# A fused state-space and deformable-convolution block: the overflow check leaves VectorE for ScalarE, and one convolution tap leaves TensorE for VectorE

### Which function is being tuned?

```python
dw = conv(om_in, dw_w, pad 1, one 3x3 filter per channel) + dw_b     # "depthwise", 9 taps
om = (omf @ om_w.T + om_b)[..., :G * P * 3]                          # omf is dw turned: 216 numbers per pixel
offset = om[..., :2 * P];  mask = om[..., 2 * P:3 * P]
...
acc = corner(y0, x0, wy0 * wx0) + corner(y0, x1, wy0 * wx1) + corner(y1, x0, wy1 * wx0) + corner(y1, x1, wy1 * wx1)
out = einsum('nglpc,nglp->nglc', acc, m);  out = out @ op_w.T + op_b
return x + out
```

### What was edited?

`NTAP` goes from 3 to 2: TensorE does taps 0 and 1, and VectorE does taps 2 to 8, three in the first half-step of a group of four rows and four in the second. The minimum over 1-|x| on VectorE goes away; ScalarE instead runs one more activation, relu(|x| - 1), summed over its elements into one number per chunk, and the branch is taken if any of these sums is above zero. The lists of all five engines are new; SyncE also counts up a semaphore after some of its waits.

```diff
-NTAP = 3
+NTAP = 2
-POOL_AHEAD = 1
-SP_AHEAD = 3
+POOL_AHEAD = 0
+SP_AHEAD = 4
...
                 nc.scalar.activation(dst[1], src, ACT.Abs).then_inc(act_own, 1)
                 nc.scalar.activation(dst[0], src, ACT.Relu, scale=-1.0)
                 nc.scalar.activation(dst[2], src, ACT.Relu)
-                act.wait_ge(act_own, n)
+                act.wait_ge(act_own, 2 * n - 1)
+                nc.scalar.activation(spare[:, :, :], dst[1], ACT.Relu, bias=minus_one, accum_out=over[:, bass.ds(NCH * t + c, 1)]).then_inc(act_own, 1)
+                act.wait_ge(act_own, 2 * n)
                 nc.scalar.activation(dst[1], dst[1], ACT.Relu, scale=-1.0, bias=one).then_inc(hat_ready, 1)
...
-                q, ky = divmod(i, 2)
-                ky += 1
+                q, part = divmod(i, 2)
...
-                for kx in range(3):
-                    k = 3 * ky + kx
+                for k in ((2, 3, 4), (5, 6, 7, 8))[part]:
+                    ky, kx = divmod(k, 3)
                     src = z[:, QR * q + ky:QR * q + ky + QR, kx:kx + W]
...
                 dve.wait_ge(hat_ready, NCH * t + c + 1)
                 h = hat[:, c % 2]
-                low = lows[:, bass.ds(NCH * t + c, 1), :].rearrange("p a r -> p (a r)")
-                own.did(nc.vector.tensor_reduce(low, h[:, :, 1].rearrange("p r a n -> p r (a n)"), axis=AX.X, op=ALU.min))
-                own.wait()
...
 SyncE:
-            ORDER = [(load_weights, 1, 1), (load_values, 1, 1), (write_values, 2, 1), (store, 2, 0), (load_values, 2, 1),
-                     (load_turned, 0, 3), (load, 0, 2), (write_values, 3, 1), (load_values, 3, 1), (load_values, 4, 1), (load_values, 5, 1),
-                     (load_values, 6, 1), (write_values, 0, 2), (load_values, 7, 1), (write_values, 1, 2), (load_values, 0, 2),
-                     (store, 3, 0), (store, 0, 1), (load_weights, 0, 2), (store, 1, 1)]
+            ORDER = [(write_values, 0, 2), (load_values, 7, 1), (write_values, 1, 2), (load_values, 0, 2), (load_values, 1, 2),
+                     (store, 3, 0), (store, 0, 1), (load_weights, 0, 2), (store, 1, 1), (load_weights, 1, 2), (write_values, 2, 2),
+                     (load_values, 2, 2), (write_values, 3, 2), (load_values, 3, 2), (load, 0, 3), (load_turned, 0, 4), (load_values, 4, 2),
+                     (store, 2, 1), (load_values, 5, 2), (load_values, 6, 2)]
```

More of the change, by code:

```diff
@@ L155, in deform_block @@
         op_t = sb("op_t", [128, C])
-        eps = sb("eps", [128, 3])
+        eps = sb("eps", [128, 4])
         three = sb("three", [3 * BC, BC], BF16)
@@ L179, in deform_block @@
         hat = sb("hat", [128, 2, CR, 3, 2, P9 * G])
-        lows = sb("lows", [128, NT * NCH, CR])
+        over = sb("over", [128, NT * NCH])
+        spare = sb("spare", [128, CR, 2 * P9 * G])
         T = sb("T", [128, 2, CR, 3, P9, 3 * G])
@@ L371, in load_turned @@
                 wait(sp, dw_ready, NQ * t)
+                sp.sem_inc(v_asked, 1)
                 sp.dma_start(z[:, :, 1:1 + H], xz[bass.ds(t, 1)].rearrange("a p r w -> (a p) r w")).then_inc(z_in, 16)
@@ L564, in _ @@
             PER = NCH * (3 + 5)
-            ORDER = [(window, 5, 0), (shift, 1, 0), (window, 6, 0), (window, 7, 0), (shift, 2, 0), (window, 0, 1), (window, 1, 1),
-                     (shift, 3, 0), (window, 2, 1), (window, 3, 1), (window, 4, 1), (shift, 0, 1)]
+            ORDER = [(window, 0, 0), (window, 1, 0), (window, 2, 0), (window, 3, 0), (shift, 0, 0), (window, 4, 0), (shift, 1, 0),
+                     (window, 5, 0), (window, 6, 0), (window, 7, 0), (shift, 2, 0), (shift, 3, 0)]
             def band(t, own):
@@ L602, in _ @@
         def _(act):
-            one, den_eps, gn_eps = eps[:, 1:2], eps[:, 2:3], eps[:, 0:1]
+            one, den_eps, gn_eps, minus_one = eps[:, 1:2], eps[:, 2:3], eps[:, 0:1], eps[:, 3:4]
             act.wait_ge(prep, 4)
@@ L765, in _ @@
             act.wait_ge(tab_ready, 1)
[L767 to L771, removed]
+            ORDER = [(weights_t, 6, 1), (evict, 6, 0), (evict, 7, 0), (weights_t, 7, 1), (load_lower, 0, 1), (load_lower, 1, 1),
+                     (load_lower, 2, 1), (load_lower, 3, 1), (hats, 2, 2), (residual, 0, 1), (evict, 0, 1), (evict, 1, 1), (hats, 3, 2),
+                     (weights_t, 0, 2), (hats, 4, 2), (evict, 2, 1), (weights_t, 1, 2), (hats, 5, 2), (turned, 0, 3), (evict, 3, 1),
+                     (weights_t, 2, 2), (hats, 6, 2), (turned, 1, 3), (evict, 4, 1), (turned, 2, 3), (weights_t, 3, 2), (hats, 7, 2),
+                     (turned, 3, 3), (weights_t, 4, 2), (hats, 0, 3), (weights_t, 5, 2), (evict, 5, 1), (hats, 1, 3)]
             def band(t):
@@ L917, in project @@
                 mm.then_inc(proj_ready, 1)
[L920 to L925, removed]
+            ORDER = [(apply, 5, 0), (offsets, 7, 1), (values, 1, 1), (project, 1, 0), (transposed, 4, 1), (taps, 1, 2), (offsets, 0, 2),
+                     (offsets, 1, 2), (transposed, 5, 1), (apply, 6, 0), (transposed, 6, 1), (apply, 7, 0), (transposed, 7, 1),
+                     (taps, 2, 2), (values, 2, 1), (project, 2, 0), (project, 3, 0), (offsets, 2, 2), (taps, 3, 2), (transposed, 0, 2),
+                     (values, 3, 1), (offsets, 3, 2), (offsets, 4, 2), (apply, 0, 1), (apply, 1, 1), (apply, 2, 1), (project, 0, 1),
+                     (transposed, 1, 2), (offsets, 5, 2), (apply, 3, 1), (transposed, 2, 2), (apply, 4, 1), (offsets, 6, 2), (values, 0, 2),
+                     (taps, 0, 3), (transposed, 3, 2)]
             def band(t):
@@ L957, in _ @@
         def _(dve):
-            for i, (ap, value) in enumerate(((eps[:, 0:1], GN_EPS), (eps[:, 1:2], 1.0), (eps[:, 2:3], DEN_EPS), (lows[:, :, :].rearrange("p n r -> p (n r)"), 1.0))):
+            for i, (ap, value) in enumerate(((eps[:, 0:1], GN_EPS), (eps[:, 1:2], 1.0), (eps[:, 2:3], DEN_EPS), (eps[:, 3:4], -1.0))):
                 nc.vector.memset(ap, value).then_inc(prep, 1)
@@ L1223, in depthwise @@
             def depthwise(t, i, own):
-                q, ky = divmod(i, 2)
-                ky += 1
+                q, part = divmod(i, 2)
                 dst = dwb[:, (q % 2) * QR:(q % 2 + 1) * QR, :]
                 acc = acc_ps.rearrange("p (r w) -> p r w", w=W)
-                if ky == 1:
+                if part == 0:
                     dve.wait_ge(taps_ready, NQ * t + q + 1)
-                for kx in range(3):
-                    k = 3 * ky + kx
+                for k in ((2, 3, 4), (5, 6, 7, 8))[part]:
+                    ky, kx = divmod(k, 3)
                     src = z[:, QR * q + ky:QR * q + ky + QR, kx:kx + W]
@@ L1278, in _ @@
             dve.wait_ge(prep, 6)
[L1279 to L1286, removed]
+            PER = NQ * (P9 - NTAP - 1)
+            ORDER = [(products, 6, 1), (scale, 2, 1), (masked, 7, 1), (bias, 1, 1), (products, 7, 1), (columns, 0, 3), (depthwise, 2, 2),
+                     (depthwise, 3, 2), (scale, 3, 1), (masked, 0, 2), (masked, 1, 2), (products, 0, 2), (final, 1, 0), (depthwise, 4, 2),
+                     (final, 2, 0), (depthwise, 5, 2), (bias, 2, 1), (final, 3, 0), (products, 1, 2), (masked, 2, 2), (bias, 3, 1),
+                     (depthwise, 6, 2), (products, 2, 2), (depthwise, 7, 2), (masked, 3, 2), (products, 3, 2), (masked, 4, 2),
+                     (scale, 0, 2), (products, 4, 2), (masked, 5, 2), (products, 5, 2), (scale, 1, 2), (final, 0, 1), (bias, 0, 2),
+                     (depthwise, 0, 3), (masked, 6, 2), (depthwise, 1, 3)]
             def band(t, own):
@@ L1304, in _ @@
             dve.wait_ge(vec_own, PER * NT)
-            nc.vector.tensor_reduce(flag[:, 0:1], lows[:, :, :].rearrange("p n r -> p (n r)"), axis=AX.X, op=ALU.min).then_inc(flag_mm, 1)
+            dve.wait_ge(hat_ready, NCH * NT)
+            nc.vector.tensor_reduce(flag[:, 0:1], over[:, :], axis=AX.X, op=ALU.max).then_inc(flag_mm, 1)
             dve.wait_ge(flag_mm, 2)
-            nc.vector.tensor_reduce(flag[0:1, 1:2], bank[0][0:1, 0:128], axis=AX.X, op=ALU.min).then_inc(flag_mm, 1)
+            nc.vector.tensor_reduce(flag[0:1, 1:2], bank[0][0:1, 0:128], axis=AX.X, op=ALU.max).then_inc(flag_mm, 1)
             dve.wait_ge(flag_mm, 3)
-            nc.vector.tensor_scalar(flagi[:, :], flag[0:1, 1:2], 0.0, None, ALU.is_le).then_inc(flag_ready, 1)
+            nc.vector.tensor_scalar(flagi[:, :], flag[0:1, 1:2], 0.0, None, ALU.is_gt).then_inc(flag_ready, 1)
             with dve.If(offset_reached_one(dve) > 0):
```

### What does the profiler show before the change?

How to read it: one execution, slowest core, us unless ns; L and a number is a source line. 1 busy time by engine, 2 the same in 40 slices (tenths; PEclk the granted TensorE clock), 3 DMA queues, 4 the chain that set the end, 5 groups by cost and what they waited for, 6 DMA issues and landing times.

```text
span 3025.7 us, 68461 instructions
## 1 busy us (share of the span) xinstructions
PE 2248.7 (74%) x21747; PEld 1340.8 (44%) x21747; DVE 2491.7 (82%) x3457; ACT 1494.5 (49%) x2938; POOL 1666.0 (55%) x2681
## 2 busy tenths in 40 slices
PE   0156565453656468899889988998999889889997
PEld 0011112121111135666566656666665666566665
DVE  9897989998969778788778877888788878778883
ACT  0164644444545234555555555555555555455553
POOL 0064653332838546666566656665666666666653
PEclk9956667777655579999999999999999999999999
DMA  9301023330000017766765566667657766775676
GB/s 353 113 0 41 0 106 125 114 108 0 0 25 0 0 40 168 192 174 164 179 192 164 162 179 190 169 174 184 194 154 185 198 171 156 186 194 164 171 185 182
DMA packets 310280, 412.68 MB, mean 136 GB/s; under 512 B 29508, under 2 KB 244040, under 8 KB 297928
## 3 DMA queue, kind: packets, MB, share of 16 engines
q1 hardware_dynamic: 236488, 378.33, 41.8%
q10 hardware_dynamic: 73728, 33.59, 6.6%
HBM read 267.88 MB, written 76.81 MB: 114 GB/s over the span
## 4 chain that ended last, share of the span: by engine, by line
DVE 25%; PE 25%; DMA 14%; issue 14%; POOL 9%; SPq 7%; ACT 3%; DVEq 1%; POOLq 0%; ACTq 0%
PE strip L873 8%; DMA z<-in_xz 6%; DMA out<-ob 6%; DVE strip L1237 5%; POOL O L510 5%; PE strip L916 5%; PE strip L905 5%; SPq L391 4%; POOL WT L503 3%; DVE WT L1133 3%; DVE T L1261 3%; DVE WT L1127 3%; DVE V L966 3%; PE bank L892 2%; DMA V<-values 2%
## 5 line engine op out<-in xcount | busy, mean ns | idle before, releaser
L1237 DVE SCALAR_TENSOR_TENSOR strip<-z,dw,strip 128x512 f32<-128x512 f32 x640 | 483.0, 755 | 143.2 <-PE strip L873 128.0
L905 PE MATMUL strip<-A,V 120*32 120x64 f32 x16384 | 533.4, 299 | 60.3 <-DMA V<-values 47.6
L905 PEld LDWEIGHTS strip<-A,V 120*32 120x32 f32 x16384 | 471.1, 128 | 107.3 <-ACT O L763 43.5
L1261 DVE TENSOR_TENSOR T<-hat 128x648 f32<-128x648 f32 x512 | 494.1, 1005 | 15.0 <-POOL Wb L555 11.4
L534 POOL TENSOR_TENSOR T<-T 128x144 f32<-128x144 f32 x256 | 145.8, 569 | 568.5 <-DVE T L1261 568.5
L873 PE MATMUL strip<-z,dwd 128*128 128x512 f32 x768 | 373.8, 624 | 33.3 <-ACT z L743 20.3
L503 POOL TENSOR_TENSOR WT<-V,A 128x512 f32<-128x512 f32 x128 | 177.1, 1385 | 367.0 <-DVE V L1079 367.0
L708 ACT ACTIVATE hat<-omb 128x288 f32<-128x288 f32 x256 | 102.9, 402 | 516.6 <-issue 196.9
L916 PE MATMUL strip<-O,op 128*128 128x512 f32 x512 | 269.6, 653 | 54.1 <-DVE ob L1276 54.1
L743 ACT ACTIVATE z<-z,zab 128x128 f32<-128x128 f32 x576 | 235.0, 488 | 143.2 <-DMA z<-in_xz 134.7
L832 PE MATMUL bank<-O,cst 128*128 128x512 f32 x256 | 242.4, 1054 | 62.8 <-POOL O L510 32.1
(11 more groups left out here) (174 smaller groups left out, 4172.6 us busy)
## 6 DMA issues: line engine op xcount, KB each, us to landing
V<-values SPq DMA_DIRECT2D x256, 480.0 KB
A<-in_xb SPq DMA_DIRECT2D x64, 1024.0 KB, 6.7
z<-in_xz SPq DMA_DIRECT2D x32, 1152.0 KB, 8.4
xn<-in_xp SPq DMA_DIRECT2D x32, 1024.0 KB, 9.3
values<-vrow SPq DMA_DIRECT2D x128, 256.0 KB
A<-WT ACTq DMA_DIRECT2D x512, 64.0 KB, 5.9
A<-WT SPq DMA_DIRECT2D x512, 64.0 KB, 5.8
out<-ob SPq DMA_DIRECT2D x128, 256.0 KB, 6.5
```

The source lines that it names most:

```text
L905: mm = nc.tensor.matmul(av_ps[32 * j:32 * j + 32, s % SG, n * 64:(n + 1) * 64], V[0:IN, v0 + 32 * j:v0 + 32 * j + 32], A_p[0:IN, :, :, j, ...
L1237: own.did_as(nc.vector.scalar_tensor_tensor(out=acc, in0=src, scalar=dw[:, k:k + 1], in1=acc, op0=ALU.mult, op1=ALU.add), "depthwise")
L1261: ins = nc.vector.tensor_tensor(dst, y, x, ALU.mult)
```

### How fast was the old version?

| | |
|---|---|
| time, median of 3 runs (lowest, highest) | 3017.99 us (3011.17, 3026.11) |
| profiled execution: its time, its span | 3027.47 us, 3025.7 us |
| share of the span busy: PE, DVE, ACT, POOL | 74%, 82%, 49%, 55% |
| chain that ended last, by engine | DVE 25%, PE 25%, DMA 14%, issue 14%, POOL 9% |
| granted TensorE clock, mean | 0.864 |

### Did it help?

The kernel now needs 1.5% less time.

| | before | changed |
|---|---|---|
| median time (lowest, highest) | 3022.05 us (3011.17, 3026.19) | 2974.88 us (2968.6, 2980.68) |
| ratio to before, 95% interval | 1 | 0.9849 [0.9811, 0.9887] |
| span of the profiled execution | 3025.7 us | 2977.2 us |

The kernel became 1.5% faster, 47 us. Beside the kernel before in another measurement it took 2975.97 against 3010.57 us, a ratio of 0.9871 [0.9828, 0.9915].

A forecast was written before the change was run, and what follows sets the result against it. The prediction took a band-loop chain repeating every 58.0 us as the bound, with no engine full. Removing 2.7 and 0.4 us and adding 0.8 saves 2.3 us per band, about 70 us over 31 bands: 3018 - 70 = 2948 us, range 2900 to 3012.

The forecast's parts named there:

- TensorE has the least room and sheds 3.6 us per band: Band loop: TensorE, busy 52.7 us per band, loses a third of its 10.8 us of taps, leaving about 49.1 us.
- Three of the four tap groups stand on the chain, so 2.3 us net leave each of the 31 bands, 70 us in all: Band loop: 2.7 us of TensorE taps and 0.4 us of reductions leave the chain, 0.8 us returns; about 70 us gained.
- The tap on TensorE: Band loop, tap groups: about 2.7 us of the TensorE work removed per band was claimed to lie on the chain.
- The check: Band loop, VectorE's eight minimum reductions: 3.6 us per band removed, of which 0.4 us was claimed to lie on the chain.
- The lists: Order of work on the engines: no term in the 70 us sum, though new lists could give more (2906 us).
- The chain repeats every 58.0 us: Band loop: period read from one wait for a stored strip at 1975.26 us to the next at 2033.24 us.
- VectorE is left with 46.5 us per band: Band loop: VectorE, busy 47.0 us, loses 3.6 us of reductions and gains 3.0 us of in-place taps, leaving about 46.5.
- ScalarE has room for eight more activations of 0.45 to 0.6 us: Band loop: ScalarE, busy 124.7 of 220 us, was claimed to have room for eight more activations per band.
- The new lists could give more, or the loads and stores hold the period: Band loop: either 3.6 us less per band (2906 us), or an unchanged period closed by loads, stores and single buffer z.
- The later load of z makes TensorE wait: Band loop, load of z issued later: TensorE waits longer; 1 us more per band gives 3049 us; slower had chance 0.10.

### Why was the prediction right in direction and too large in size?

The main cause of the measured 47 us: the long bands went. Of 28 bands in the middle of the loop 17 took 59.5 us or more before and 3 after, while the shortest stayed at 57.3 and 57.2 us. In the kernel before the long bands are exactly the 17 in which four projection matmuls, behind a wait of TensorE for a strip buffer, ran at least in part at the lower of TensorE's two clock levels (2.53 to 3.78 us in place of 1.98 us); they took 61.07 us on average, the other 11 took 58.02.

No part of the change removes them with profit alone. In the old lists the tap must leave TensorE: with the check alone moved 14 such bands stay and the kernel takes 1.0016 of the time before, with the tap moved too 3 stay and it takes 0.9957. In the changed kernel slow projection matmuls cost little (9 bands with them 58.40 us, 19 without 58.38 us; in a second trace 58.94 and 58.17 us), but VectorE's time counts. New lists alone measured 1.0028, new lists and the moved check 0.9917, and all three parts 0.9849 and, beside the kernel before a second time, 0.9871. The check is what the gain hangs on: with only the minimum put back on VectorE (and off ScalarE) the changed kernel took 3021.36 us, 1.0066 of the kernel before; with a minimum of the same size added in another place, whose result nothing uses, it took 3008.19 us against 2975.97 us. VectorE's time explains about 1.2 of these 2.0%; the rest is open. Nor is VectorE's busy time alone what sets the band: new lists with three taps and the minimum keep VectorE busy 48.10 us in a band of 59.61 us, the changed kernel 49.11 us in 58.39 us.

- *TensorE has the least room and sheds 3.6 us per band.* This held: its busy time fell from 53.93 to 49.79 us per band, of which 144.6 against 204.6 us in 1100 us are the taps.
- *Three of the four tap groups stand on the chain, so 2.3 us net leave each of the 31 bands, 70 us in all.* This is the step that failed. The mean band became 1.5 us shorter (59.87 to 58.39). The tap on TensorE was put at 2.7 us of each band, 1.9 us net of VectorE's longer half-step: with the third tap alone put back there, 2.5 us more of its work per band, the band was 58.49 us, and by the ratios (0.9917 against 0.9849 and 0.9871) the tap is worth 0.5 to 0.7% of the kernel, which is an estimated 0.5 to 0.7 us per band. The check was put at 0.4 us: in the new lists eight unused operations of its size cost 1.3 us per band, in the old lists moving the check gained nothing (1.0016). The lists were put at nothing: with check and tap moved they brought the kernel from 0.9957 to 0.9849 and 0.9871. The chain had loads, stores and four engines in it; when one link was shortened, TensorE waited for the next, above all for the load of `V` (28.6 to 63.1 us in 1100 us), and its share of the chain fell from 25 to 10% of the span where GpSimd's rose from 9 to 23%. That 2974.88 us still lies within 2900 to 3012 us is in part luck: the tap was put too high, and the check and the lists too low.
- *The chain repeats every 58.0 us.* That was read from one pair of stores, which lay in two short bands (58.25 and 57.78 us, granted clock 0.97 and 1.00). The mean band was 59.87 us. The difference of 1.9 us, the time of the long bands, is the time of which the change won 1.5 us, and it was not in the forecast.
- *VectorE is left with 46.5 us per band.* It was 49.11 us. From the kernel before's 48.51 us the eight reductions of 0.444 us took 3.55 and the four taps of 0.755 us put back 3.02, which makes 47.98 us. The scaling of `xn`, four times per band at 987 in place of 687 ns (1.2 us), and the products, sixteen at 1026 in place of 997 ns (0.5 us), more than cover the 1.1 us that are left. With eight unused minima per band added to the changed kernel its busy time rose by 1.5 and the band by 1.3 us; at that rate these 1.1 us cost an estimated 1 us per band.
- *ScalarE has room for eight more activations of 0.45 to 0.6 us.* The activation took 0.55 us and the read-out of its sum 0.22 us more, which was not counted. The conclusion held: with no check on any engine the kernel took 2976.64 us against 2975.97 us with it.
- *The new lists could give more, or the loads and stores hold the period.* Both are partly so. With the check moved and three taps, the lists brought the kernel from 1.0016 to 0.9917 of before; without either move they made it slower (1.0028). And no kernel's bands came clearly under 57 us (shortest of 28: 56.6 to 58.1 us), whatever was taken from TensorE or VectorE.
- *The later load of z makes TensorE wait.* It did not: ScalarE, which prepares z for the taps, waited 31.4 us in 1100 us for the load where it had waited 82.3, and TensorE's idle time before the taps fell from 8.9 to 0.0 us.

That the lower clock lengthens the band in the kernel before rests on the 28 bands of its trace, and on two more kernels with the old lists: with the check moved, 14 bands with slow projection matmuls took 61.06 us on average and 14 without 58.20; with check and tap moved, 3 took 60.90 and 25 took 58.23. In one long and one short band, alike for 40 us, the wait for a stored strip makes 1.57 us and the slower matmuls 2.5 us (3.78 for 1.98 us and 1.75 for 1.05 us). No run held the clock fixed, so its share of the gain is not separated from that of the waits. Two things are open: what makes the long bands of the new lists while the minimum is on VectorE, where with three taps only 2 of 28 bands have slow projection matmuls and 14 are long (granted clock 0.942 in these, 0.964 in the others), and what sets the floor of about 57.5 us common to all lists.

### What carries over to other kernels?

Cut the trace of a loop into its periods before a chain is read from it: a chain through one short period hides the time that the long ones lose, and a shortest period that does not move, as here, points to fewer disturbances and not to less work as the source of a gain. When several engines are 80 to 90% busy, a saving on one may need a second one on another before it shows (here new lists alone 1.0028, moved check alone 1.0016, together 0.9917), so try the parts of a change in pairs. To price an engine's time apart from latency, put in an operation of the same size that nothing waits for; what it costs less than the real one is not explained by the engine's time.

### What did the hardware show that was not expected?

The same VectorE multiplication of 128x512 elements takes 0.69 us or 1.43 us. The timeline of VectorE in the changed kernel has both within 10 us:

```profile
2047.36 0.69 DVE L1222 TENSOR_TENSOR xn<-xn,alpha 128x512 f32<-128x512 f32 x1
...
2056.91 1.43 DVE L1222 TENSOR_TENSOR xn<-xn,alpha 128x512 f32<-128x512 f32 x1
```

and GpSimd's at those times:

```profile
2043.33 0.36 POOL L560 TENSOR_TENSOR Wb<-Wb,T 128x80 f32<-128x80 f32 x1
2047.53 0.87 POOL L539 TENSOR_TENSOR T<-T 128x144 f32<-128x144 f32 x1 [3.84 <-DVE T L1264]
...
2056.53 1.27 POOL L567 TENSOR_TENSOR xn<-xn,beta 128x512 f32<-128x512 f32 x1
```

The short one started while GpSimd was idle; GpSimd's operation that began during it took 0.87 us, where the median of that line is 0.50. The long one started 0.38 us after the start of a GpSimd operation of 1.27 us. Here the engine that began second took longer. Over the whole changed kernel 31 of the 128 `xn` scalings started while GpSimd was idle and took 0.68 to 0.69 us; the 31 that started during GpSimd's `xn` addition took 1.39 to 1.73 us. In the kernel before, 91 of the 128 started while GpSimd was idle and none during its `xn` addition. The median is 969 ns in the changed kernel and 686 ns in the kernel before. The lists alone do not do this: with three taps put back in the changed kernel the median is 692 ns. The Trainium skill, "SBUF — State Buffer", section "Who interferes with whom", says that a VectorE instruction with two SBUF inputs contends with a GpSimd instruction that reads SBUF, that the port pair they share is an exclusive lock, and that the order of issue decides who blocks. The trace agrees: the long scaling ended 0.55 us after GpSimd's operation, not far from the 0.69 us that it takes alone. This is why a sum of unloaded prices misses 1.2 us per band here in the `xn` scaling alone.
